# Attention outputs normalised between two turns of 32x32 blocks on DVE, and a beginning in halves

## The edit

In both attentions the result of `values` is no longer transposed by PE. DVE turns it in blocks of 32x32 from PSUM into `osum` (two instructions per chunk), takes the reciprocals and multiplies in place, and turns the blocks back into `yt` (one instruction). PE's `outputs` and `merge` and ACT's `osum` and `merge` steps are gone, with the PSUM banks that they held; `yt` has two buffers; the output weights lie in another order of rows on the host.

```diff
-            def bring(s, n, a, g):                    # on ACT
-                act.wait_ge(pv_full[s], GROUPS * n + 2 * a + 2)
-                nc.scalar.activation(osum[s][:, a, :], banks[:, g, 0:SEQ], ACT.Copy).then_inc(o_done[s], 1)
-
-            def merge(s, n, g):                       # on ACT
-                act.wait_ge(yt_full[s], 1 * n + 1)
-                nc.scalar.activation(yt[s][:], banks[:, g, 0:TOK], ACT.Copy).then_inc(yt_done[s], 1)
...
-            def outputs(s, n, g):                     # on DVE
-                src = banks[:, g, :].rearrange("p (h c) -> p h c", c=32)
-                dve.wait_ge(ot_full[s], 1 * n + 1)
+            def bring(s, n, a, g):                    # on DVE
+                if a == 0 and not is_first(n):
+                    dve.wait_ge(yt_done[s], n)
+                dve.wait_ge(pv_full[s], GROUPS * n + 2 * a + 2)
+                nc.vector.transpose(osum[s][:, :, a, :], banks[:, g, 0:SEQ].rearrange("p (k q) -> p k q", q=32)).then_inc(o_done[s], 1)
+
+            def outputs(s, n):
+                src = osum[s][:].rearrange("p k a c -> p (k a) c")
+                dve.wait_ge(o_done[s], HALVES * n + HALVES)
                 nc.vector.reciprocal(recip[s][:], src[:, :, 2 * HD:2 * HD + 2]).then_inc(scaled[s], 1)
                 dve.wait_ge(scaled[s], 2 * n + 1)
-                nc.vector.tensor_tensor(y[s][:]..., src[:, :, 0:2 * HD]..., recip[s][:]..., ALU.mult).then_inc(scaled[s], 1)
+                values = src[:, :, 0:2 * HD].rearrange("p k (b c) -> p k b c", b=2)
+                nc.vector.tensor_tensor(values, values, recip[s][:].unsqueeze(3).to_broadcast([P, SEQ // 32 * HALVES, 2, HD]),
                                         ALU.mult).then_inc(scaled[s], 1)
+                dve.wait_ge(scaled[s], 2 * n + 2)
+                if n >= AHEAD:
+                    dve.wait_ge(out_full[s], n - AHEAD + 1)
+                nc.vector.transpose(yt[s][n % AHEAD][:].rearrange("p (k a c) -> p k a c", a=HALVES, c=2 * HD), osum[s][:, :, :, 0:2 * HD]).then_inc(yt_done[s], 1)
...
-            def outputs(s, n, g):                     # on PE
-                pe.wait_ge(o_done[s], HALVES * n + HALVES)
-                for qb in range(QB):
-                    for a in range(HALVES):
-                        done = nc.tensor.transpose(banks[:, g, ...], osum[s][:, a, qb * P:(qb + 1) * P], ident[:])
-            def merge(s, n, g):                       # on PE
-                pe.wait_ge(scaled[s], 2 * n + 2)
-                for t in range(TILES):
-                    done = nc.tensor.transpose(banks[:, g, t * P:(t + 1) * P], y[s][:, t, :], ident[:])
```

```diff
+            def idle(times):
+                for _ in range(times):
+                    nc.tensor.matmul(banks[:, 7, 0:P], nothing, nothing, start=True, stop=True, skip_group_check=True)
...
+            pe.wait_ge(nothing_made, 1)
+            idle(9)
+            fold(0)
+            pe.wait_ge(made, 2)
+            idle(1)
+            turn_back(0)
+            idle(1)
+            pe.wait_ge(first_there, DMA)
+            direct_keys(0)
+            fold(1)
+            idle(2)
+            turn_back(1)
+            idle(1)
+            direct_keys(1)
...
+            def warm(s, n, k, g):
+                last.wait(pe, g)
+                for i in range(2):
+                    nc.tensor.matmul(banks[:, g, i * P:(i + 1) * P], ident[:], ident[:], start=True, stop=True)
...
-            sp.dma_start(wqb, d_in["qk_b"]).then_inc(weights0, DMA)
             for half, there in enumerate((weights0, weights0b)):
                 pairs = bass.ts(half, HEADS // 4)
+                sp.dma_start(wqb[:, pairs], d_in["qk_b"][:, pairs]).then_inc(there, DMA)
                 sp.dma_start(wqa[:, pairs], d_in["qk_a"][:, pairs]).then_inc(there, DMA)
+                if half == 0:
+                    sp.dma_start(xt[A0][0][:], d_in["xt"][:, 0:TOK]).then_inc(first_there, DMA)
...
-            act.wait_ge(weights0, 2 * DMA)
-            act.wait_ge(weights0b, DMA)
-            act.dma_start(wv[A0][:], d_in["v_w0"]).then_inc(weights1, DMA)
...
+            act.wait_ge(nothing_made, 1)
+            nc.scalar.activation(tables[:], nothing[:, 0:1], ACT.Identity)
```

More of the change, by code:

```diff
@@ L73 @@
 CAUSAL = 2
-BARE = ('load', 'late', 'scale', 'keys', 'resid', 'fetch', 'norm', 'store')
+BARE = ('load', 'late', 'scale', 'keys', 'resid', 'fetch', 'norm', 'store', 'outputs')
 KIND = {
[L80 to L83, removed]
+    "a": ("warm", A0), "b": ("v", A0), "c": ("pass1", A0), "d": ("qk", A0),
+    "e": ("early", A0), "f": ("pass2", A0), "g": ("maxima", A0), "h": ("values", A0),
+    "i": ("project", A0), "j": ("turn", A0), "k": ("osum", A0), "l": ("outputs", A0),
+    "m": ("norm", A0), "n": ("causal", A0), "o": ("resid", A0), "p": ("load", A0),
     "q": ("fetch", A0), "r": ("gated", F0), "s": ("hidden", F0), "t": ("down", F0),
@@ L86 @@
     "y": ("qk", A1), "z": ("v", A1), "A": ("pass1", A1), "B": ("maxima", A1),
[L87 to L91, removed]
+    "C": ("pass2", A1), "D": ("values", A1), "E": ("project", A1), "F": ("turn", A1),
+    "G": ("early", A1), "H": ("osum", A1), "I": ("outputs", A1), "J": ("norm", A1),
+    "K": ("resid", A1), "L": ("fetch", A1), "M": ("route", F1), "N": ("lora", F1),
+    "O": ("expert", F1), "P": ("down", F1), "Q": ("norm", F1), "R": ("resid", F1),
+    "S": ("store", F1),
 }
@@ L102 @@
[L102 to L111, removed]
+        "abcccdaccacccecccfcffffffgfhffhfffffhfccacccacccacccacahagaabidfffffffffffjhffffhfrhhrbidccccsjccccscccc"
@@ new lines @@
+        "rrgscccccccfffffccffffhffffchfcffcsghhtbdsffffsffufiyfzsffcccscfchhcffccftffhjAAAhbAAcAcAAArrAAAsAAcAAsu"
+        "BdycsCCCisCCCCCjtrrAAgAAAAsAAAsCAAsAAAAACDDCCCcCcBCccCcDDsczcCCCCCCEcCCCfDutfCcyCfCfDCCCffcDFfcCffcffMDh"
+        "gffhfNEzffOuAAAfAAAAAhfhfAfbfAAffyAFffhfAfhffAfffAMAhPiBhdNObCCAAACCCCACACAADCCACCADAAACCjACCAAADcDBcccr"
+        "dcrCCzCCCcCcCCcCDCCDCccCccCCsgCicsccccscfcjccfffDDfcfcfcsfErErtsusygFsfzsfMtPfhhffffAAfAuAAhAfAfhfAAbfyA"
+        "fffhffFfAfANfAfhAMfiAfAfdBOhNhbACACCCACAACACCDACACCAAADCACAACACADCjBDcczdccPCCCCCCccCDcCccCCDCcCCcrCcrCC"
@@ new lines @@
+        "gDDcccsfcffcfifcccfsffsjcccEscrrtsgusfysfsOhhEfzftffffffAAAfhAfAhAfufAbAffAAAFAPyffAfffhhAfAAdMffFhihbNB"
+        "OjPAACACCCCAACCACDACADACCrCCAAAACrCAAAcCcDBDcczscdiCCCCcCCcMscCjcNcrcCrCCcCCDDCCCCgEscccccscfffccfDDfcct"
+        "cfcffsusysgfszFEtOhMfffhfAANAuAfAAAfAAfyfffhhfffbfAAfffAffhAhffAAfdAPfBOhhAAAFbACACCACAACCACAAACiCAADDCC"
+        "CCCACACDcccBPcMDjzrCCCNCcdCCcCCODDCCCCccCcCrCccCDDcEisgcsccFcjccfffcsfcfcsfccrrctsufhfEfygsfsfsMfthzPffA"
+        "AAffAAuhAyNAffhffAfAOAffbFAAAAAfffAfhhffffBfdPhAAhAACACCCCAACCCAACDADAACACCACCACbAMDCiccDBzcNOdccCcCjCCC"
@@ L112 @@
+        "CCCDCCcCccDCcCCCDcCcrDrgciccEsccsccfcffsfcfcffcjsfcffhtfFrrffufhffgysEsMszsAAAfAhhfAffAfAbAAtAfffANffhfA"
+        "AaufAfyhfiAfAPfOhhjFBrMrNACACACACACACACCDAACCACDACAACCAACACsBsDDzsCCCPCCCCisCCCCEtjDDCCruryCCsCFsDDzMsEA"
+        "AAAAsAAtAAAOAAAAuNPyAOaAaFaaMPBNOAaAAAAAPAACACACaCAACCACGCDCCACDCACACCCDBCCCCCDzCCCaDDCCCaCaCECCaCDDFaaM"
+        "aaEaNOFaaMPNOaaP"
     ),
     "dve": (
-        "aaaaaabavcaaadaavgvvaaaaaaaaaaaabghdjlrbhaaraaaadjalaaaaargraaaaaaaaaaaagtbdwhyzaajaaaalaatAAAAAArhAArbA"
@@ L115 @@
[L115 to L119, removed]
@@ L120 @@
-        "gtrwryGNzAAAAAAAAAbAthwAAAAyAQAjJhlBNrrAAAAAAAAAAAARAAAABjlzEQrtGwRJryNEAAAAAAAAAAtAGwAAQzyAJAARNQBRAAAA"
-        "AAAAAAAAIAAAAQBRzEGJENGJNQRQR"
+        "cbccccdcccvecccvcgvkvcccccccccccckglbidmkrklrbicccmdcccccccccrgrcccccccccccckgbkdtlwiyccmczcckccctAAAkAb"
+        "AAAArrAAAAwccAAAAcBlydcimtrrAAAAAAgAAAAAAAAAHAccBccHcIczcEwcJtcyHcccMHIgEkwzJAAAAAAAkAAbAAyAAAAlAMkBidkb"
+        "PAAAAAAAmAAHAAAAAAAcHBcccdzcrrccccccclIicHgccmcccccccHcIcErQJrtwEygzMtPJwkAAAAAAAkAAbAyAlAAkAAAiBMdkbAAA"
@@ new lines @@
+        "AAAmAAAAAAAAAAHQBcczccdHcccccIccrcrgHHccclciImcccPcQcEccrcrtwgJykEztAAAAwAkAAbAAAAAPAyAJAlAMkkiBmdQbAAAA"
+        "AAlAAPHArAAAAAAAcrBHcccczicMmcdccccrrcIHgEcccccccccHctwcIcQyJgEztwMkAAAAAAAAAybAAkAAlAAkAdBPJkAAbAAAAAAA"
+        "AAAAAHiAAccBmMczHrccQIdPccccHlrcccEigmJcccHccQccccccrrtcwIgyEMtzwkPAAAAAAJykQAAAAbAAAAAAlBdkAAkAAAAPAAAA"
+        "HAAAAbAAMiBcHzcmcdcccccclcccIrHrgcHiccccmccEcIJcccctQrwrygEzkMAAAAkAAAAbAtAAwAlAAyAiAPkmJkBrMrAAAAAAAAAA"
+        "QAHAAAAAlBzHPiImEQJtHwrryzMHIAAAAEAAAtAAwAAAAAPyJAQAMBPAAAAAAAAAAAAGQAAHAAPBQHzIHEJHIMEJMPQPQ"
@@ new lines @@
+        "CCCCCCssCfjfffsfffsrrfsusyFssffffffffffuffyffffFfNfffffffdNOCCCCCCCCCCCCCCCCjdCCCCCCCCCCCCCrCrCCffffffss"
+        "fjfsrsrussyssffffOfffffffffufffFyffffffdffFNOjCCCCCCCCCCCrCCCCrCsCCCCCCdsjCrrCNCCCCCCCsCffffsfffussysfsF"
+        "ffffOuNffffyfffffffffffffdfffOFCCCCCCCCCCCCCCCCjrCCNCCCCdCCOCCCCCrCCCssFjfffsfsfrrfusffyfsfsfsffffufyNff"
+        "fffOfFfffffffdfffCCCCCCCCCCCCCCCCNOdCCjCCCCCCCCCCCCCCrrssfffffffjssfffrfFruffffyssfssfffffffNffffufyffff"
+        "OjFrrNCCCCCCCCCCCCCCCCsssCCCCCCsCCjCCCCrCuryCCCFssssONuyOFNOCCCCCCCCCCCCCCCCCCCCCCCCCCCCCCCCFNFONO"
@@ L137 @@
```

(126 more changed lines are left out.)

32 lines of the change are left out of this document (5 added, 27 removed).

## What the kernel has to compute

```python
# A0: causal attention, 16 heads of 8
att = einsum('bhtd,bhsd->bhts', q, k) / sqrt(8)
att = softmax(where(causal, att, min))
y = einsum('bhts,bhsd->bhtd', att, v).transpose(0, 2, 1, 3).reshape(16, 256, 128)
x = layernorm(x + y @ o_w.T + o_b)
x = layernorm(x + ffn0(x))
# A1: full attention, 16 heads of 8
attn = softmax(einsum('bqhe,bkhe->bqhk', q, k)) / sqrt(128)
out = einsum('bihv,bvhd->bihd', attn, v).reshape(16, 256, 128)
x = layernorm(x + out @ W_out + b_out)
x = layernorm(x + ffn1(x))
```

## The kernel as it stood

| what | value |
| --- | --- |
| time, median of 3 | 914.33 us |
| the profiled execution | 914.29 us, span in the trace 912.6 us |
| PE busy | 871.0 us (95%), 7160 matmuls |
| DVE busy | 670.0 us (73%) |
| ACT busy | 493.7 us (54%) |
| POOL busy | 194.6 us (21%) |
| chain that ended last | PE 58%, DVE 19%, issue 9%, DMA 6%, ACT 4% |
| mean granted clock of TensorE | 0.983 of full speed |

### One profiled run, no edit

One profiled execution on the slowest core, in us unless ns is written; L12 is line 12 of the kernel. 1 busy time (PEld: TensorE's weight loads), 2 busy tenths in 40 slices (PEclk: granted clock), 3 DMA queues, 4 the chain that ended last, 5 costly groups with the idle time before them and its releaser, 6 DMA issues.

```text
span 912.6 us, 19418 instructions
## 1 busy us (share of the span) xinstructions
PE 871.0 (95%) x7160; PEld 688.0 (75%) x7160; DVE 670.0 (73%) x2393; ACT 493.7 (54%) x958; POOL 194.6 (21%) x395
## 2 busy tenths in 40 slices
PE   6979899999999999999999999999999999999996
PEld 4757687887768886788777887778876887778754
DVE  4666728777899579975798859994798749654864
ACT  2233456547657646643656546673565655663382
POOL 6222212002410223021500224011330224010201
PEclk9988899999999999999999999999999999999999
DMA  6432222221332024302142033210433022002200
GB/s 220 130 90 62 63 71 71 80 74 32 94 113 73 1 88 132 98 2 60 55 127 65 14 88 115 74 43 8 119 104 89 2 71 62 10 13 76 82 9 12
DMA packets 47821, 63.77 MB, mean 70 GB/s; under 512 B 5472, under 2 KB 41648, under 8 KB 43024
## 3 DMA queue, kind: packets, MB, share of 16 engines
q1 hardware_dynamic: 45472, 57.14, 21.8%
q10 hardware_dynamic: 2256, 5.40, 1.7%
HBM read 47.48 MB, written 14.29 MB: 68 GB/s over the span
## 4 chain that ended last, share of the span: by engine, by line
PE 58%; DVE 19%; issue 9%; DMA 6%; ACT 4%; SPq 2%; POOL 2%; ACTq 0%; POOLq 0%; DVEq 0%
PE banks L1152 17%; PE banks L1083 7%; PE banks L1065 7%; PE banks L1012 6%; DVE top L785 6%; PE banks L1134 4%; PE banks L1208 4%; DMA krow<-scratch 3%; DVE x L866 2%; PE banks L953 2%; PE banks L1181 2%; DVE banks L774 1%; PE banks L962 1%; PE banks L1062 1%; ACT L632 1%
## 5 line engine op out<-in xcount | busy, mean ns | idle before, releaser
L632 ACT ACTIVATE prob<-banks 128x384 f32<-128x384 f32 (+1 forms) x512 | 246.8, 554 | 108.6 <-PE banks L1065 51.4
L785 DVE TENSOR_REDUCE top<-banks 128x2 f32<-128x512 f32 (+1 forms) x268 | 166.3, 680 | 25.2 <-PE banks L1012 19.7
L1065 PE MATMUL banks<-qrow,krow 75*128 75x256 bf16 x992 | 149.3, 266 | 8.8 <-ACT prob L632 3.6
L774 DVE CUSTOM_DVE_ANT_0 banks<-banks,above 128x128 f32<-128x128 f32 x448 | 144.6, 388 | 17.6 <-PE banks L1012 14.7
L563 POOL TENSOR_TENSOR ln_rstd<-ln_var,minus_half 128x2 f32<-128x2 f32 x64 | 44.8, 703 | 421.8 <-DVE ln_var L856 421.5
L1012 PE MATMUL banks<-krow,qrow 72*128 72x256 bf16 x752 | 123.9, 275 | 2.2 <-DMA krow<-scratch 0.7
L1083 PE MATMUL banks<-prob,v 128*32 128x256 f32 (+1 forms) x2048 | 119.6, 365 | 1.9 <-POOL prob L570 1.5
L1065 PEld LDWEIGHTS banks<-qrow,krow 75*128 75x128 bf16 x992 | 88.0, 100 | 41.4 <-ACT prob L632 8.8
L1152 PE MATMUL banks<-hid,wh 128*128 128x256 f32 x512 | 117.2, 384 | 0.0
L1152 PE MATMUL banks<-glu,wh 128*128 128x256 f32 x512 | 116.6, 381 | 0.0
L1152 PEld LDWEIGHTS banks<-hid,wh 128*128 128x128 f32 x512 | 96.3, 192 | 13.4 <-issue 0.8
(11 more groups left out here) (123 smaller groups left out, 1176.6 us busy)
## 6 DMA issues: line engine op xcount, KB each, us to landing
qrow<-scratch SPq DMA_DIRECT2D x30, 576.0 KB
krow<-scratch SPq DMA_DIRECT2D x90, 192.0 KB
scratch<-split SPq DMA_DIRECT2D x93, 128.0 KB, 1.8
xt<-in_xt SPq DMA_DIRECT2D x16, 128.0 KB, 3.1
x<-in_x SPq DMA_DIRECT2D x16, 128.0 KB, 4.2
wh<-in_wh ACTq DMA_DIRECT2D x2, 1024.0 KB, 8.5
out<-xout SPq DMA_DIRECT2D x16, 128.0 KB, 1.9
qrow<-tsplit SPq DMA_DIRECT2D x90, 8.0 KB, 2.0
```

The lines of the kernel that those rows point to most:

```text
L632: nc.scalar.activation(prob[s][:, j % 2, g, 0:wide], banks[:, b, 0:wide], ACT.Exp, scale=1.0 / float(np.sqrt(np.float32(HD))) if s == A0 e ...
L774: done = nc.vector.tensor_tensor_reduce(out=bank[:, g * wide:(g + 1) * wide], in0=bank[:, g * wide:(g + 1) * wide], in1=above[:, 2 * P - w ...
L785: nc.vector.tensor_reduce(out=dst, in_=src, axis=AX, op=ALU.max, negate=True).then_inc(maxed[s], 1)
L1065: done = nc.tensor.matmul(bank[:, kb * SEQ:(kb + 1) * SEQ - q0], krow[s][n % DEEP[s]][0:ROWSM, h, kb * P:(kb + 1) * P], qrow[s][n % DEEP[s ...
```

## Measured

The edit saved 1.5% of the run time.

The changed kernel takes 903.27 us, the median of four runs (899.58 to 906.39), beside 914.28 us before, the median of four. The ratio is 0.9852, with a 95% interval of 0.9811 to 0.9893. That is 13.5 us less (9.8 to 17.3); the two medians by themselves are 11.0 us apart. The prediction had 31 us less, and its range ended at 897 us. The profiled execution took 901.59 us, its span is 899.9 us.

A forecast was written before the change was run, and what follows sets the result against it. The prediction took TensorE (PE) to bound the kernel, busy for 871.0 of 912.6 us. Its sum was 914.3 - 31.9 - 3 - 3 + 2 + 5 = 883.4 us; it predicted 883 us, 8 in 10 between 872 and 897 us.

The forecast's parts named there:

- the first: On PE: taking out the transposes of outputs and those back saves 19.5 and 12.4 us, 31.9 us together, nearly in full.
- All other terms: Beginning 3 us and clock 3 us saved; idle products 2 us and PE's added waits for DVE 5 us lost.
- DVE's added turns, 5 us given back: In full stretches PE waits more for DVE's maxima and sums, as DVE takes over 96 turns: 5 us lost.
- the estimate of 41 us: DVE's 96 turns, judged by a 425 ns copy of 128x256 out of PSUM, bring DVE from 670 to about 711 us.
- way to the other side: Turns take twice a copy's time, DVE gains over 80 us and becomes the bound in stretches: about 920 us; slower 0.06.
- The beginning, 3 us: At the start, weight halves let first scores start earlier and early activation moves ACT's 1.3 us table load: 3 us saved.
- The clock and the idle products, 3 us for and 2 us against: Near 57 to 64 us idle products keep PE's clock up, saving 3 us; at the end and in full gaps they cost 2 us.

## Looking back

### Why the prediction missed the size

The direction was right: faster, by 13.5 us (ratio 0.9852), and not 31 us. The step that failed is the first: that PE bounds the kernel, its gaps are short, and so the 192 transposes that leave its list take nearly their full 31.9 us off the time. That term is the main cause of the miss. With 192 transposes of the same size put back into the changed kernel and nothing else touched, the kernel took 17.6 us more (12.9 to 22.4; ratio 1.0045). So their PE time is worth 17.6 us there and not 31.9 us, which is 14.3 of the 17.4 us missed. All other terms, which the forecast had at a net cost of 1 us, cost 4.1 us together, as that kernel is so much slower than the one before; 17.6 - 4.1 = 13.5 us. The products put back wait for their bank alone and nobody waits for them, so they price PE's time and not the waits of the old path. The term failed twice, in the size of what was removed and in what a removal returns.

**The size.** The 31.9 us were the busy times of the two groups of transposes. Records on PE overlap: a transpose is recorded for 275 ns and, in a full stretch, holds its successor up for 0.11 us. From start to start the 192 transposes took 23.5 us. The Trainium skill, Perfetto Trace Analysis, section Identifying the Most-Contended Engine, says that the busy share of matmuls is no good measure of how near TensorE is to its limit, and sends the reader to the share of peak arithmetic and the busy share of weight loads instead. This case agrees that the first share misleads: matmuls were busy for 95% of the span and weight loads for 75%, and with 15.5 us of products left out the kernel before gained only 4.4 us.

**What it returns.** In the orders of the kernel before, PE isn't the only bound. With four of the six transposes per attention left out of that kernel, and no work moved and no order changed, 15.5 us of PE's time left and the kernel took 4.4 us less (ratio 0.9952, interval 0.9922 to 0.9982, so 1.6 to 7.1 us). In the middle of the run (from 122 to 842 us before, with the bulk of all four stages) PE's list, each product counted with the median distance to the next one, got 12.1 us shorter, and 8.2 us came back as waits, the time beyond these medians, with DVE and ACT as busy as before. PE reaches the next score product sooner and meets something that isn't ready: those waits of `pass2`, the score products for the exponentials, for a small load that leave a gap grew from 1.8 to 2.8 us, and others by less each.

**Why 4.4 of 15.5 us in one kernel and 17.6 of 21.4 us in the other.** This isn't shown. The two results don't say that adding is dearer than removing, as each can be read both ways: the second is also what taking 192 products out of the kernel with them gives back. What differs is the kernel around them, above all its orders. In the changed kernel's middle PE's list is 17.2 us shorter than before, 8.4 us are back as waits and 3.4 us are lost to a stretch at half clock, so that 5.5 us are won. In the kernel with the transposes put back, the waits were already 5.9 us longer than before, so only 2.5 of these 8.4 us go with the shorter list and the rest with the moved work and the new orders.

**DVE's added turns, 5 us given back.** The 96 turns took 42.2 us against the estimate of 41 us, and DVE's busy time rose by 34.0 us, as its multiplications and reciprocals were there already. With the turns cut to an eighth of their columns, which took 19.9 us, the changed kernel ran 2.7 us faster, within the noise; the 5 us are neither confirmed nor ruled out. The forecast's way to the other side, that turns take twice a copy's time, didn't occur: 440 and 445 ns. But a slower kernel exists by another way. The same turns in the old orders, set where ACT's copies had run, made it slower than before by 2.3% (ratio 1.0230), and by 0.7% with small turns. The forecast took the new order strings for a detail. By an estimate from the ratios, 1.0230 to 0.9852 is 35 us, of which the new beginning is 6 us and the other idle products about 4 us; that leaves over 20 us for the new orders. It stands against one placement of the turns in the old ones, so a better placement there may need less.

**The beginning, 3 us.** Alone it gave 6.3 us (ratio 0.9931, interval 0.9898 to 0.9964, so 3.3 to 9.3 us), its 14 idle products among it. The term was too small.

**The clock and the idle products, 3 us for and 2 us against.** Without any idle products the changed kernel took 4.3 us more (0.9899 against 0.9852, the intervals overlap), and the first 120 us had 30.7 us at half clock instead of 17.1 us. So the forecast's net gain of 1 us had the right sign as far as can be told, and its size can't be told from the 4.3 us. What was not foreseen is the middle. The kernel before runs from 116 to 857 us without a fall of the clock; in the profiled execution of the changed one it fell once there:

```profile
480.00:487.00 7.00, 7.00 (x25) 5.70 (x24) 5.46 (x25) 3.84 (x7) 0.64 (x1) 0.52 0.06 19
```

Ahead of it lies a gap of 1.37 us on PE, which waited for an exponential of ACT until 479.7 us. The gap alone doesn't settle it: with small turns the same kernel had a gap of 1.37 us at 478.5 us, and the clock stayed full. The changed kernel's four runs had mean clocks of 0.980 to 0.989 and took 906.39 to 899.58 us.

**What stays open.** Which of ACT's exponentials, DVE's maxima and the small loads would have to become shorter, or which order changed, for PE's time to count in the kernel before wasn't tried, and neither was another place for DVE's turns in the old orders. How the single terms add up isn't closed either. A gain of 17.6 us for the removal, 6.3 us for the beginning and 4.3 us for the idle products leaves, by an estimate, some 15 us that the moved work and the new orders cost; each of these numbers has an interval of 3 to 6 us to either side.

### What to carry to other kernels

Take a product's cost from start to start or from the chain, not from the length of its record; here that made 23.5 us of 31.9. Take even this as the most that a removal can return on an engine that is 95% busy and is fed by others in turn. What does return depends on the orders around it, here 4.4 of 15.5 us in one kernel and 17.6 of 21.4 us in the other, and a run that only leaves the work out shows it. Where steps of several engines are woven in fixed orders, a change that moves work between engines and the new orders are one change: here the moved work without the new orders was slower.

### What the runs showed that was not expected

- Short waits on PE leave no gap in the records: in the middle of the changed kernel 8.4 us of added waits raised the idle time by only 2.6 us.
- The clock can fall in mid-run after short waits: once for 6.8 us in the changed kernel, after 1.37 us of waiting that ended at 479.7 us, and for 13.7 us in all between 120 and 840 us in the kernel with the turns on DVE in the old orders, where the kernel before has none. Gaps of 1.24 us at 492.5 us in the kernel with fewer transposes and of 1.37 us with small turns were followed by no fall.
- A turn of 128x256 in 32x32 blocks takes the same time from PSUM (440 ns) and from SBUF (445 ns).
